# Max, mask and score matmuls of an attention stage issued as four matmuls of 32 columns each

### What does this kernel compute?

```python
q = jnp.concatenate([q_c, _apply_rope(q_e, cos, sin)], axis=-1)   # [b, 16, 1024, 16]
k = jnp.concatenate([k_c, _apply_rope(k_e, cos, sin)], axis=-1)
scores = jnp.einsum('bhqd,bhkd->bhqk', q, k) * scale
causal = jnp.tril(jnp.ones((t, t), dtype=bool))
scores = jnp.where(causal[None, None], scores, -jnp.inf)
att = jax.nn.softmax(scores, axis=-1)
y = jnp.einsum('bhqk,bhkd->bhqd', att, v)
```

### Which lines change?

Every max matmul, mask matmul and score matmul, which had 128 columns of weights, becomes four with 32 columns of weights, each writing its own 32 partitions of the same bank. All four stream the same moving operand, and the semaphore is incremented by the last. The sums over values are as they were.

```diff
                 diag = k0 + w == P * (i + 1)
-                ins = pe.matmul(sm[:, max_bank(k), 0:w], qa[0:AUG, slot, hh, P * i:P * (i + 1)], ka[0:AUG, slot, hh, k0:k0 + w],
-                                start=True, stop=not diag)
+                for r in range(0, P, 32):
+                    ins = pe.matmul(sm[r:r + 32, max_bank(k), 0:w], qa[0:AUG, slot, hh, P * i + r:P * i + r + 32],
+                                    ka[0:AUG, slot, hh, k0:k0 + w], start=True, stop=not diag)
                 if diag:
-                    ins = pe.matmul(sm[:, max_bank(k), w - P:w], identb[:], maskb[:], start=False, stop=True)
+                    for r in range(0, P, 32):
+                        ins = pe.matmul(sm[r:r + 32, max_bank(k), w - P:w], identb[:, r:r + 32], maskb[:], start=False, stop=True)
                 ins.then_inc(m_pe.sem, 1)
...
                         hh = 2 * p + x
-                        ins = pe.matmul(st[:, hh, off:BANK], ka[0:AUG + PARTS, q, hh, P * j:P * (j + 1)],
-                                        qa[0:AUG + PARTS, q, hh, BANK * c + off:BANK * (c + 1)], start=True, stop=True)
+                        for r in range(0, P, 32):
+                            ins = pe.matmul(st[r:r + 32, hh, off:BANK], ka[0:AUG + PARTS, q, hh, P * j + r:P * j + r + 32],
+                                            qa[0:AUG + PARTS, q, hh, BANK * c + off:BANK * (c + 1)], start=True, stop=True)
                     ins.then_inc(a_st.sem, 1)
```

### What does the profiler show before the change?

One profiled execution on the slowest core, in us unless ns is written; L12 is line 12 of the kernel. 1 busy time (PEld: TensorE's weight loads), 2 busy tenths in 40 slices (PEclk: granted clock), 3 DMA queues, 4 the chain that ended last, 5 costly groups with the idle time before them and its releaser, 6 DMA issues. The chain is left out here.

```text
span 2448.5 us, 41562 instructions
## 1 busy us (share of the span) xinstructions
PE 2145.0 (88%) x12805; PEld 1304.4 (53%) x12805; DVE 1512.9 (62%) x3217; ACT 1024.6 (42%) x1517; POOL 647.4 (26%) x959
## 2 busy tenths in 40 slices
PE   5699999999999999999999999859986998999890
PEld 4334453453444444444444444347865887888680
DVE  3577768768767767777777777163223544544463
ACT  1216636636636635645645546611112433433110
POOL 2103213113113113113212111115761101000676
PEclk9769999999999999999999999969998999999995
DMA  3515514514514514425424431144664333332786
GB/s 106 130 30 119 109 55 95 144 49 103 133 55 107 128 47 116 117 49 119 120 55 116 105 77 58 51 156 153 214 217 155 112 120 129 108 102 92 226 252 199
DMA packets 185408, 283.42 MB, mean 116 GB/s; under 512 B 22940, under 2 KB 152604, under 8 KB 178972
## 3 DMA queue, kind: packets, MB, share of 16 engines
q1 hardware_dynamic: 170876, 245.30, 36.3%
q0 software_dynamic: 14336, 35.67, 4.8%
HBM read 145.79 MB, written 135.00 MB: 115 GB/s over the span
## 5 line engine op out<-in xcount | busy, mean ns | idle before, releaser
L1007 DVE TENSOR_REDUCE mx<-sm 128x1 f32<-128x512 f32 (+3 forms) x1536 | 764.0, 549 | 134.6 <-PE sm L600 126.1
L817 ACT ACTIVATE prob<-st 128x1024 f32<-128x1024 f32 (+3 forms) x768 | 582.3, 811 | 369.3 <-PE st L645 368.9
L597 PE MATMUL sm<-ka,qa 96*128 96x512 bf16 (+3 forms) x1536 | 489.3, 347 | 44.5 <-DVE mx L1007 20.3
L894 POOL TENSOR_SCALAR_AFFINE_SELECT prob<-prob 128x256 f32<-128x256 f32 x512 | 207.8, 412 | 812.7 <-ACT prob L817 808.4
L645 PE MATMUL st<-qa,ka 99*128 99x512 bf16 (+3 forms) x1536 | 377.5, 335 | 30.9 <-ACT prob L817 12.5
L597 PEld LDWEIGHTS sm<-ka,qa 96*128 96x128 bf16 x1536 | 147.1, 99 | 420.7 <-DVE mx L1007 304.3
L660 PE MATMUL pv<-prob,v 128*32 128x512 f32 (+3 forms) x3072 | 332.6, 505 | 1.4 <-POOL prob L894 1.0
L600 PE MATMUL sm<-maskb,identb 128*128 128x128 bf16 x1024 | 235.8, 231 | 0.0
L645 PEld LDWEIGHTS st<-qa,ka 99*128 99x128 bf16 x1536 | 129.5, 100 | 138.2 <-ACT prob L817 38.2
L570 PE MATMUL st<-big,w_qk 128*128 128x512 f32 x384 | 170.0, 602 | 7.0 <-DVE big L974 6.5
L877 POOL TENSOR_TENSOR parts<-res,parts 128x512 bf16<-128x512 f32 x64 | 74.0, 1156 | 365.3 <-ACT parts L778 266.0
(11 more groups left out here) (198 smaller groups left out, 3191.3 us busy)
## 6 DMA issues: line engine op xcount, KB each, us to landing
qk_parts<-parts SPq DMA_DIRECT2D x64, 384.0 KB, 3.2
ka<-qk_parts SPq DMA_DIRECT2D x192, 128.0 KB, 7.4
queues<-zero SPq DMA_DIRECT2D x32, 640.0 KB, 3.7
xg<-queues SPq DMA_DIRECT2D x40, 512.0 KB, 4.1
expert_out<-eo SPq DMA_DIRECT2D x40, 512.0 KB, 2.9
qa<-qk_parts SPq DMA_DIRECT2D x32, 384.0 KB, 5.4
h_rows<-hx SPq DMA_DIRECT2D x8, 1024.0 KB, 4.4
qa<-qk_parts SPq DMA_DIRECT2D x32, 256.0 KB, 5.6
```

The lines of the kernel that those rows point to most:

```text
L597: ins = pe.matmul(sm[:, max_bank(k), 0:w], qa[0:AUG, slot, hh, P * i:P * (i + 1)], ka[0:AUG, slot, hh, k0:k0 + w], start=True, stop=not diag)
L817: a(prob[:, n % 4, :, off:BANK], st[:, 2 * p:2 * p + 2, off:BANK], ACT.Exp).then_inc(a_exp.sem, 1)
L894: nc.gpsimd.affine_select(out=at, in_=at, compare_op=ALU.is_ge, fill=0.0, base=0, pattern=[[0, 2], [1, P]], channel_multiplier=-1).then_in ...
L1007: nc.vector.tensor_reduce(mx[:, hh, kk:kk + 1], sm[:, max_bank(k), 0:w], AX.X, ALU.max, negate=True).then_inc(m_dve.sem, 1)
```

### How fast was the old version?

| | us |
|---|---|
| median of 3 runs | 2446.29 |
| profiled execution | 2450.2, span 2448.5 |
| PE (TensorE) busy | 2145.0 (88%) |
| DVE (VectorE) busy | 1512.9 (62%) |
| ACT (ScalarE) busy | 1024.6 (42%) |
| POOL (GpSimd) busy | 647.4 (26%) |
| max matmuls, L597 | 489.3, x1536, mean 347 ns |
| score matmuls, L645 | 377.5, x1536, mean 335 ns |
| sums over values, L660 | 332.6, x3072, mean 505 ns |
| mask matmuls, L600 | 235.8, x1024, mean 231 ns |

### Did it help?

Change in run time: +2.3%.

The changed kernel takes 2502.04 us (median of 4, 2499.12 to 2504.32) against 2446.03 us for the kernel before in the same session (4 runs): ratio 1.023, 95% interval 1.0212 to 1.0247. It is 56 us slower, where 2404 us was forecast.

The account below looks back on a forecast made before the run. TensorE was taken to set the pace in attention, VectorE close behind. Gaps of 0.18 us in 384 steps make 69 us; 60% of that, some 42 us, gives 2404 us, 8 times in 10 between 2365 and 2460 us.

Parts of the forecast that it names:

- the gaps at the sums: Attention, at both edges of each sum: 0.09 us lost each, 0.18 us in 384 steps, 69 us on TensorE, 60% arriving.
- the pieces overlap: Attention's split blocks: the four pieces should overlap like the sums' groups, so the streaming time stays.
- TensorE's time as streaming and gaps alone: Attention on TensorE: streaming time stays and both gaps go, saving 69 us, of which some 42 us reaches the end.
- the way to the slower side: Four-group start of 0.04 us paid by 4096 split matmuls: 164 us less 69 saved, about 2540 us; chance of slower 0.20.

### Why was the prediction wrong?

**The main cause.** Splitting each matmul in four takes the core from 41,562 to 66,138 instructions, and TensorE runs out of them in attention. The new time is idle time in which no other engine is waited for: 89.5 us ahead of the four groups of attention matmuls, against 9.5 us before (5.3 and 4.2 us ahead of max and score matmuls). It stands in the middle of blocks, as between one mask matmul at 972.79 us and its three siblings at 976.55 us, and it ends 2.2 to 3.3 us after the start of a 16 KB packet of instructions in 29 of 30 cases. With the number of instructions kept, but three of the four pieces of a block streaming only 4 columns, the kernel takes 2500.4 us, like the changed kernel's 2502.0; with only the first piece of each block issued it takes 2384.7 us. The 116 us between them are the price of 23,616 nearly empty matmuls and weight loads. (Both leave 96 of 128 partitions at old values; they are for timing only.)

**Where the supply fails.** Instructions come as DMA packets, and those that TensorE stood waiting for started late, behind the kernel's own transfers. In the 2 us before the packet started, those transfers kept the 16 DMA engines over 90% busy in 27 of the 29 cases, but only for 18 of the 145 other instruction packets in attention. The transfers were there before the change too, filling the engines for 436 us of attention in stretches of up to 15.5 us, and cost nothing in this way: packets were 15.5 us apart (median). With 6.5 us between packets, TensorE uses up what it holds before the next one starts. The number of instructions is shown as the cause by the two runs above; the part of the transfers is read from the traces alone, as no run moved or shrank them.

The Trainium skill, "Runtime: NRT & Kernel Launch", section "Instruction fetch mechanics", says that instructions come in 16 KiB blocks of 256 and that the fetch is hidden, since the engine dispatches more slowly than it is supplied. The blocks agree with this trace (195 packets, 3.19 MB); that the fetch is hidden does not hold in these stretches, where TensorE stood still for up to 5.7 us at a time.

**Right, but too small: the gaps at the sums.** The prediction read about 0.09 us lost ahead of each sum and 0.09 us behind it, 69 us in all, and took 60% of that, 42 us. Both gaps went as forecast. Ahead of a sum the distance fell from 150 to 59 ns, which is the 0.09 us. Behind it, it fell from 998 to 860 ns, which is 0.14 us, because the 0.04 us that the forecast kept for starting four groups isn't paid either when the groups of one block follow those of another (the sum itself lasts 1.02 instead of 1.06 us): 860 ns is two passes of 427 ns and 6 ns more. That makes 0.23 us in each of 384 steps, 88 us on TensorE. With only the first piece of each block issued, which has this gain and no extra packets, the kernel is 62 us faster than before: at most 70% of the 88 us arrived, near the 60% that was guessed. TensorE's waits for ScalarE's exponentials (25.9 us, from 12.5) and for VectorE ahead of max matmuls (20.4 us, from 16.4) took part of the rest. The Trainium skill, "TensorEngine Tiling (Array Packing)", section "Key Properties", says that changing the tiling mode drains TensorE. The trace agrees in that TensorE loses 0.09 us at the change to 32 columns and 0.14 us at the change back, and neither with one shape throughout.

**Right: the pieces overlap.** A block of four pieces takes the time of one matmul: 219 against 218 ns from a 512-column max block to the next scores, 59 against 59 ns from a 128-column mask to the scores behind it.

**Wrong: TensorE's time as streaming and gaps alone.** The forecast took it that a block's streaming time stays when it is split in four, and so carried the gap savings over to the end. That is the step that failed: the streaming time did stay, but the supply of 24,576 more instructions was a second limit, and it had no term in the sum. The runs put it at 116 us. The matmuls of attention go from 4,096 to 16,384 beside 3,072 for the sums, each with a weight load, in about the same time. The trace before had rows for asking: one instruction packet every 15.5 us, and DMA engines filled by the kernel's own transfers for as long at a time. Its three idle times of 1.6 to 1.9 us that ended 2.8 to 3.1 us after a packet are of another kind: the DMA engines were free, and the packet came 3.1 us after the one ahead of it.

**Wrong: the way to the slower side.** The rival that the forecast priced was a four-group start of 0.04 us paid by every split matmul, with the masks likeliest to pay, 164 us in all and 2540 us as the time. No block pays it. That it pointed to the slower side was not by its mechanism: the fetching of the extra instructions, there only as something that "would add to it", was the whole loss.

**The sum as it came out.** With only the first piece of each block issued the kernel takes 62 us less than before. That is the gaps, together with 6 us less idle time for instructions (3.8 against 9.5) and the clock at its lower level for 51 instead of 75 us of attention (at most 12 us). The changed kernel takes 117 us more than that run. Of these, 86 us are idle time for instructions (89.5 against 3.8), and the clock at its lower level for 143 instead of 51 us is at most 46 us, if all work there takes twice as long. The clock's share is a bound from the traces and was not isolated by a run; that the clock falls with the idle times is seen where TensorE is busy 3.0 of 6.5 us and is then granted 0.65 of its clock over the next 3.5 us, and in 20 of the 27 lower stretches, which begin during such an idle time or less than 2 us behind it.

### What carries over to other kernels?

Before a matmul is split into pieces that run side by side, count the instructions as well as the columns: the pieces cost no streaming time, but each brings its own matmul and weight load, and TensorE can use up what it holds before the next packet arrives. Idle time put down to issue between two equal matmuls, ending some 3 us after an instruction packet started, is the sign of it. Beforehand, set the distance between instruction packets, divided by the factor by which the instructions grow, beside the longest stretch in which the kernel's own transfers fill the DMA engines (here 15.5 us fell to 6.5 us beside up to 15.5 us). Whether spreading those transfers out would save the split kernel was not tried. One shape throughout is worth having (about 62 us here, for 384 changes there and back), provided it's reached without multiplying the instructions.

### What did the runs show of the hardware that was not expected?

- The cost of instructions is not proportional to their number: 7,872 more cost 14 us, 15,744 more on top of these cost 102 us.
- Packets of instructions start late while the kernel's own transfers fill the DMA engines: 27 of the 29 that TensorE stood waiting for came behind 2 us of engines over 90% busy, against 18 of 145 others.
- These 29 packets take 0.95 to 1.6 us on their DMA engine, and TensorE goes on only 1.2 to 1.7 us after their end; one lack of instructions can last 5.7 us.
- At the full clock the four pieces of a block mostly start within 9 to 12 ns of one another (the middle half of 3,427 blocks). In some stretches the fourth starts 40 to 50 ns behind the others (1063.496, .497, .500 and .546 us); this lag isn't paid from block to block, since the fourth group stays as far behind.
- A change from 128 to 32 columns and back costs 0.09 us going in and 0.14 us coming out (medians at the full clock).
